# A fused attention and feed-forward layer: one turn of x in stage T put a product later, attention's first scores taken out of the scalar engine earlier, first rows of x loaded in stage U

## What was changed

In T: the first turn for unit 3 (made while unit 2 is multiplied) stands behind the first product and no more ahead of it; the root for unit 3's normalisation is taken behind the eviction of product 12 and ahead of the fourth turn, with its reciprocal on VectorE one step sooner; the last weight rows' high halves (`w_high_sums(e, 3)`) and their store go out one unit later, and the early loads of U's weights move by one unit; in units 1 and 2 an eviction and the turn beside it change places. In U: for the last block the two absolute values and the two exponentials of B's first items are issued between the snapshots, not behind them; the y operand of B's second visit is loaded as soon as U's last product is done. For B: the first two rows of x have buffers of their own and are loaded while U runs; rows 2 and 3 are loaded at B's start, and GpSimd adds bo one row ahead.

```diff
@@ a_sync @@
-            if 1 <= u <= 5:
-                u_load_early(e, u - 1)
+            if 2 <= u <= 6:
+                u_load_early(e, u - 2)
 ...
-            if u == 0:
+            if u == 1:
                 w_store(e, 3)
@@ a_tensor @@
-            turns = (3, 4, 5, 6) if u == 0 else (2, 3, 4, 5) if u == 1 else (0, 2, 4, 5)
+            turns = ((3, 4, 5, 6), (2, 3, 4, 5), (1, 2, 4, 5))[u] if u < 3 else (0, 2, 4, 5)
@@ a_vector @@
                 for i in (2, 3):
                     a_ycombine(e, u + 1, i)
                     a_ylow(e, u + 1, i)
-                if u + 2 < NU:
-                    a_stats2(e, u + 3)
+                    if i == (2 if u == 1 else 3) and u + 2 < NU:
+                        a_stats2(e, u + 3)
@@ a_scalar @@
         a_norm(e, 3)
-        w_high_sums(e, 3)
         a_tevict(e, 7)
         a_thigh(e, 3)
         for u in range(1, NU):
             n = 8 * u
             more = u + 1 < NU
-            if more and u >= 2:
+            if more and u >= 3:
                 turn(u + 1, 0)
             a_tevict(e, n)
+            if more and u in (1, 2):
+                turn(u + 1, 0)
             a_tevict(e, n + 1)
             a_thigh(e, n // 2)
-            if more and u == 1:
-                turn(u + 1, 0)
 ...
             a_tevict(e, n + 4)
+            if u == 1:
+                a_root(e, u + 3)
             if more:
                 turn(u + 1, 3)
             if u + 2 < NU:
-                a_root(e, u + 3)
+                if u > 1:
+                    a_root(e, u + 3)
                 a_norm(e, u + 3)
             a_tevict(e, n + 5)
+            if u == 1:
+                w_high_sums(e, 3)
@@ u_sync @@
                 b_load_t(e, 0)
                 b_load_t(e, 1)
+                load_xrow(e, 0)
+                load_xrow(e, 1)
 ...
+                if n == 2 * NU - 1:
+                    e.wait_ge(s_up, 14 * NU)
+                    b_load_y(e, 1)
                 e.wait_ge(s_ul, n + 1)
@@ u_scalar @@
+        def snapshot(n, k):
+            e.wait_ge(s_up, 7 * n + k + 1)
+            if n >= 2 and k == 0:
+                e.wait_ge(s_ue, 4 * (n - 1))
+            e.copy(usnap[n % 2].ap()[:, k * 512:(k + 1) * 512],
+                   ubank(n)[(1, 2, 1)[k]].ap()).then_inc(s_us, 1)
+
+        for n in range(2 * NU - 1):
+            for k in range(3):
+                snapshot(n, k)
             if n > 0:
                 high(n - 1)
-        for n in range(2):
-            b_absolute(e, n)
-            b_exponential(e, n)
-        high(2 * NU - 1)
+        n = 2 * NU - 1
+        e.wait_ge(s_ue, 4 * n)
+        b_absolute(e, 0)
+        b_absolute(e, 1)
+        snapshot(n, 0)
+        b_exponential(e, 0)
+        snapshot(n, 1)
+        b_exponential(e, 1)
+        snapshot(n, 2)
+        high(n - 1)
+        high(n)
@@ stage B @@
+    xfe = [at("xfe0", 203, 1024, F32), at("xfe1", 207, 1024, F32)]
+
+    def xrow(f):
+        return xfe[f] if f < 2 else xfin[f % 2]
+
+    def load_xrow(e, f):
+        e.dma_start(out=xrow(f).ap(), in_=xr3[block_of[f]]).then_inc(s_xf[f % 2], 16)
@@ b_sync @@
-        e.wait_ge(s_up, 14 * NU)
         e.wait_ge(s_ust[0], 64)
         e.wait_ge(s_ust[1], 64)
-        b_load_y(e, 1)
         b_load_u(e, 1)
-        load_x(0)
-        load_x(1)
+        for f in (2, 3):
+            e.wait_ge(s_xf[f % 2], 16)
+            load_xrow(e, f)
 ...
-            if n in finish and finish[n] + 2 < NBLK:
+            if n in finish and 4 <= finish[n] + 2 < NBLK:
                 e.wait_ge(s_fin, finish[n] + 1)
-                load_x(finish[n] + 2)
+                load_xrow(e, finish[n] + 2)
@@ b_gpsimd @@
+        def add_bias(f):
+            e.wait_ge(s_xf[f % 2], 16 * (f // 2 + 1))
+            e.tensor_tensor(xrow(f).ap(), xrow(f).ap(), bo_row.ap(),
+                            op=OP.add).then_inc(s_xb, 1)
+
+        add_bias(0)
         for n in range(NI):
 ...
             if n in finish:
                 f = finish[n]
-                e.wait_ge(s_xf[f % 2], 16 * (f // 2 + 1))
-                e.tensor_tensor(xfin[f % 2].ap(), xfin[f % 2].ap(), bo_row.ap(),
-                                op=OP.add).then_inc(s_xb, 1)
+                if f + 1 < NBLK:
+                    add_bias(f + 1)
                 e.wait_ge(s_fin, f + 1)
```

More of the change, by code:

```diff
@@ L1112, in b_sync @@
     def b_sync(e):
-        def load_x(f):
-            e.dma_start(out=xfin[f % 2].ap(), in_=xr3[block_of[f]]).then_inc(s_xf[f % 2], 16)
-        e.wait_ge(s_up, 14 * NU)
         e.wait_ge(s_ust[0], 64)
         e.wait_ge(s_ust[1], 64)
-        b_load_y(e, 1)
         b_load_u(e, 1)
-        load_x(0)
-        load_x(1)
+        for f in (2, 3):
+            e.wait_ge(s_xf[f % 2], 16)
+            load_xrow(e, f)
         for n in range(NI):
@@ L1335, in update @@
                 o = b_o.ap()[:, s * 1024:(s + 1) * 1024]
-                e.scalar_tensor_tensor(o, o, b_li.ap()[:, s:s + 1], xfin[f % 2].ap(),
+                e.scalar_tensor_tensor(o, o, b_li.ap()[:, s:s + 1], xrow(f).ap(),
                                        op0=OP.mult, op1=OP.add).then_inc(s_fin, 1)
```

## What the kernel has to compute

```python
x = L0_attn_x                                   # (8, 4096, 1024)
h = layernorm(x)
q, k, v = h @ Wq.T + bq, h @ Wk.T + bk, h @ Wv.T + bv
scores = q @ k.T / sqrt(1024)
scores = where(causal, abs(scores), -inf)       # scores * sign(scores)
x = x + softmax(scores) @ v @ Wo.T + bo
h = layernorm(x); hp = h shifted by one row
r = sigmoid((mu_r*h + (1-mu_r)*hp) @ W_r)
k = square(relu((mu_k*h + (1-mu_k)*hp) @ W_k))
x = x + r * (k @ W_v)
```

## The kernel as it stood

| | |
|---|---|
| time, median of 3 runs | 3280.7 us (3274.46 to 3282.2) |
| profiled execution, its own time / span of its slowest core | 3303.24 us / 3301.7 us (core 3) |
| spans of cores 0 to 5 | 3291.6 to 3301.7 us, granted clock 0.984 to 0.985 |
| spans of cores 6, 7 | 3272.2, 3264.6 us, granted clock 0.994, 0.993 |
| TensorE busy (core 3) | 3234.1 us, 98% of the span |
| VectorE / ScalarE / GpSimd busy | 1515.9 / 1066.2 / 441.4 us |
| chain that ended last | PE 89%, DVE 3%, DMA 2%, ACT 2% |
| stage T (u = 1 on) / U / B starts, core 3 | about 235 / 540 / 899 us |

### Its profile

One profiled execution on the slowest core, in us unless ns is written; L12 is line 12 of the kernel. 1 busy time (PEld: TensorE's weight loads), 2 busy tenths in 40 slices (PEclk: granted clock), 3 DMA queues, 4 the chain that ended last, 5 costly groups with the idle time before them and its releaser, 6 DMA issues.

```text
span 3301.7 us, 43020 instructions; the slowest of 8 cores (3264.6 to 3301.7 us)
## 1 busy us (share of the span) xinstructions
PE 3234.1 (98%) x15754; PEld 1552.1 (47%) x15754; DVE 1515.9 (46%) x2316; ACT 1066.2 (32%) x1688; POOL 441.4 (13%) x241
## 2 busy tenths in 40 slices
PE   7998999999979999999999999999999999999999
PEld 3444444444444554544544544544444444444444
DVE  6586554111233433434443333344655535666564
ACT  3355444212211222212221222234466633333322
POOL 7410000122222101102020012000100000000000
PEclk9999889999989999999999999999999999999999
DMA  5346565364554343415324333442653353333231
GB/s 163 115 144 203 154 207 175 101 218 140 152 174 134 103 134 115 138 52 175 125 91 136 125 112 112 134 158 88 218 184 147 118 186 143 115 111 132 102 115 64
DMA packets 138957, 455.40 MB, mean 138 GB/s; under 512 B 12032, under 2 KB 12288, under 8 KB 133504
## 3 DMA queue, kind: packets, MB, share of 16 engines
q1 hardware_dynamic: 120128, 383.45, 36.4%
q0 software_dynamic: 18624, 69.21, 5.6%
HBM read 292.18 MB, written 160.43 MB: 137 GB/s over the span
## 4 chain that ended last, share of the span: by engine, by line
PE 89%; DVE 3%; DMA 2%; ACT 2%; issue 1%; DVEq 1%; POOL 1%; SPq 0%; ACTq 0%; POOLq 0%
PE ps L503 9%; PE ps L506 9%; PE ps L505 9%; PE ps L1197 7%; PE ps L1195 7%; PE ps L1196 7%; PE ps L1231 7%; PE ps L1232 7%; PE ps L1233 7%; PE ps L1563 3%; PE ps L1564 3%; PE ps L1562 3%; PE ps L631 3%; PE ps L632 3%; PE ps L633 3%; PE ps L1208 2%
## 5 line engine op out<-in xcount | busy, mean ns | idle before, releaser
L1195 PE MATMUL ps<-yk,tk 128*128 128x512 bf16 (+2 forms) x1216 | 422.2, 352 | 7.6 <-DMA yk<-yops 7.6
L1196 PE MATMUL ps<-yk,tk 128*128 128x512 bf16 (+2 forms) x1216 | 422.2, 352 | 0.0
L1197 PE MATMUL ps<-yk,tk 128*128 128x512 bf16 (+2 forms) x1216 | 421.5, 352 | 0.0
L1232 PE MATMUL ps<-uk,b_ph 128*128 128x512 bf16 x1056 | 401.5, 380 | 0.0
L1231 PE MATMUL ps<-uk,b_ph 128*128 128x512 bf16 x1056 | 401.4, 380 | 0.0
L1233 PE MATMUL ps<-uk,b_pl 128*128 128x512 bf16 x1056 | 401.3, 380 | 0.0
L1263 ACT ACTIVATE b_a<-ps,c_q 128x512 f32<-128x512 f32 (+3 forms) x144 | 93.9, 652 | 878.7 <-PE ps L1197 878.7
L1252 DVE TENSOR_SCALAR_CACHE_REDUCE b_js<-b_a,b_nm 128x512 f32<-128x512 f32 (+1 forms) x112 | 78.8, 703 | 432.0 <-ACT b_a L1263 429.9
L1327 DVE SCALAR_TENSOR_TENSOR b_o<-b_o,b_al,ps 128x512 f32<-128x512 f32 x224 | 164.9, 745 | 182.6 <-PE ps L1233 181.9
L631 PE MATMUL ps<-yt,mrow 128*128 128x512 bf16 x512 | 206.1, 402 | 3.0 <-DVE yt L695 3.0
L632 PE MATMUL ps<-yt,mrow 128*128 128x512 bf16 x512 | 205.7, 402 | 0.0
(11 more groups left out here) (176 smaller groups left out, 5350.4 us busy)
## 6 DMA issues: line engine op xcount, KB each, us to landing
yk<-yops SPq DMA_DIRECT2D x92, 512.0 KB, 7.4
uk<-uops SPq DMA_DIRECT2D x92, 512.0 KB, 7.5
yops<-yt SPq DMA_DIRECT2D x32, 1024.0 KB, 8.9
yl<-yops SPq DMA_DIRECT2D x42, 512.0 KB, 11.1
xin<-x SPq DMA_DIRECT2D x32, 512.0 KB, 10.2
tops<-tout SPq DMA_DIRECT2D x32, 512.0 KB, 5.8
uops<-uout SPq DMA_DIRECT2D x16, 1024.0 KB, 6.3
tk<-tops SPq DMA_DIRECT2D x16, 1024.0 KB, 12.6
```

What stands on the lines that cost most here:

```text
L1195: e.matmul(out, th, yh, start=cc == 0, stop=False, skip_group_check=True)
L1196: e.matmul(out, th, yl_, start=False, stop=False, skip_group_check=True)
L1197: t = e.matmul(out, tl, yh, start=False, stop=cc == 7, skip_group_check=True)
L1232: e.matmul(out, ph[:, ks], ul, start=False, stop=False)
```

## Measured

Run time went down by 0.95%.

| | before | after |
|---|---|---|
| time | 3278.4 us (median of 4, 3274.46 to 3282.2) | 3245.55 and 3246.63 us |
| ratio | | 0.9905, 95% interval 0.9887 to 0.9922 |
| profiled execution, spans by core | 3264.6 to 3301.7 us | 3235.5 to 3244.0 us |
| granted clock by core | 0.984 to 0.985 (0 to 5), 0.994, 0.993 (6, 7) | 0.997 to 0.998 |

The kernel is about 31 us (0.95%) faster. Here and in all experiments, executions in which one die ran at a lower clock than the other are left out; of the changed kernel these were two (3421.6 and 3477.7 us).

A forecast was written before the change was run, and what follows sets the result against it. TensorE, busy for 98% of the span, was taken as the bound, so only its idle time and clock could give. 6.5 + 6.9 + 21, about 34 us off 3280.7, gave 3246 us, between 3226 and 3260.

The forecast's parts named there:

- stage T: Ahead of unit 2's first product: of an 8.3 us wait for normalised x, about 6.5 us go.
- U's last block: End of U: VectorE's sums no longer late, 4.4 us go, and matmuls behind at clock 0.50 halve, 2.5 us more.
- the start of B: B's first items: 16 of 17.8 us of waits for y's load and b_p go, plus 5 us for slow matmuls.
- up to 26 us more: Stage T, 320 to 460 us: shorter wait may spare the stretch at clock 0.81, in executions that have it.
- more such stretches: Slow stretch at 0.81 in more executions or again in B, costing 30 us and more, 3281 us or above; slower 0.02.

## Looking back

### Why the prediction was right, and where one of its steps was wrong

The prediction said 3246 us, 34 us less than before: 6.5 from stage T, 6.9 from U's last block, 21 from the start of B. The kernel took 3245.6 and 3246.6 us. But the kernel before took 3276 to 3278 us (medians) in the runs beside it and not 3280.7, so the gain was 31 us. The term for T was not there, the other two gave 29.0 us in place of 27.9, and the baseline stood lower: that the time came out to within 1 us is luck. The 2 us between 29.0 and 31 lie within the interval.

**The main cause.** The gain comes from idle time of TensorE that was taken away at the end of stage U and the start of stage B, with the matmuls at half clock behind each piece. The stretch from the end of T to the end of the span took 2698.3 us before (2698.6 with T's changes alone) and 2669.3 us after. Up to 1000 us, which holds the whole turn from U to B, TensorE was idle in it for 21.4 us before (mean of eight cores; 19.5 with T's changes alone) and for 0.5 us after; the rest of the 29 us is matmuls that no longer run at half clock. With the changes to U and B alone, T untouched, the kernel ran at 0.9914 of the time before, the full change at 0.9905, with overlapping intervals (0.9900 to 0.9928, 0.9887 to 0.9922). With T's changes alone it ran at 0.9995 (0.9984 to 1.0005).

**U's last block: right.** The prediction priced VectorE's late sum at 4.4 us of idle time and 2.5 us for the 5 us of matmuls behind it at half clock, 6.9 in all. Putting ScalarE's old order back cost 6.4 us (2675.7 against 2669.3 us from the end of T on), with the wait at 4.35 us and a granted clock of 0.54 in the 5 us after it, half clock but for its last part. Half clock is 1.2 GHz of 2.4. By the Trainium skill, "TensorE: Matmul & The Clock Gate", section "What's actually happening", the array's clock is cut to half when it has been idle and activity brings it back; the traces agree, at 0.54 behind this gap of 4.35 us and at 0.50 behind one of 7.7 us with x's loads put back to B's start.

What ScalarE's early start changed can be read from its own timeline in the changed kernel (core 2), where the absolute values and the first exponential now stand between U's snapshots:

```profile
851.76 0.69 ACT L1285 ACTIVATE b_a<-ps,c_q 128x512 f32<-128x512 f32 x1 [13.16 <-PE ps L1219]
853.10 0.37 ACT L1285 ACTIVATE b_a<-ps,c_q 128x128 f32<-128x128 f32 x1 [0.65 <-PE ps L1219]
855.74 0.58 ACT L995 COPY usnap<-ps 128x512 f32<-128x512 f32 x1 [2.27 <-PE ps L506]
856.34 1.28 ACT L1298 ACT_TABLE_LOAD   x1
857.64 0.72 ACT L1298 ACTIVATE b_p<-b_a,b_nm 128x512 f32<-128x512 f32 x1
```

VectorE's maxima are done by 854.2 us and its first sum for U starts at 863.5 us, as soon as its product is there. In the kernel before (core 3) the second maximum began only at 891.8 us, and the first sum behind it at 892.0.

**The start of B: right in kind, a little small.** The prediction counted 16 us of 17.8 us of waits for y's load and for x, and 5 us of slow matmuls, 21. With U's 6.4 taken from the 29.0 us behind T, 22.6 us are left. Putting y's load back to B's start cost 7.4 us (mean of eight cores): on four of them TensorE waited 6.7 to 7.1 us for it, on the other four 3.8 to 3.9. The prediction read its 7.6 us on a core of the slower kind. Putting the loads of the first rows of x back cost 17.4 us from the end of T on, or 16.7 us of the time (3262.8 against 3246.1 us): GpSimd waits 14.3 us for x, its sum holds VectorE, VectorE the next maximum, ScalarE the next exponential, TensorE the next transpose, twice, for 7.7 and 3.0 us on the core that was slowest, and the matmuls behind run at 0.50 and 0.66. That is the largest single part of the change. The three parts put back one at a time cost 31.2 us, and together they gave 29.0: the wait for y had hidden a part of the wait for x, whose two waits sum to 11.4 us (mean of eight cores) with x's loads alone put back and to 10.2 in the kernel before.

**Stage T: the failed step.** The prediction took the 8.3 us wait for normalised x ahead of unit 2's first product (read on core 3, where TensorE went idle at 290.3 us and not at 290.1) for a cost, allowed 1 to 3 us to stay, and booked 6.5 us. The first half held: the wait fell to 2.2 us. But the time did not follow. Unit 2's first product starts at 291.3 us with T's changes and at 299.9 with T untouched (means of eight cores; the 1.9 us turn now stands behind it), but unit 3's first product at 346.9 and 346.7 us, and T ended at a mean of 570.4 us in both. So all of the gain was lost within unit 2. The two timelines of ScalarE, on cores that did not have the slow stretch described below, show why. Before (core 7):

```profile
300.86 0.43 SPq L550 DMA_DIRECT2D yops<-yt  x1
...
308.60 1.90 ACT L723 CAST yt<-ytmp 128x2048 bf16<-128x2048 f32 x1 [6.25 <-DMA yops<-yt]
...
339.82 4.63 ACT L671 ACTIVATE xin<-xin,nmri,rinv 128x1024 f32<-128x1024 f32 x4 [2.62 <-DVE nmri L655]
```

After (core 7) the same three events stand at 302.70, 311.48 and 341.82 us. The buffer for unit 3's y is free only when unit 1's y is stored, and the last quarter of that store is issued behind the store of T's output item 6. Nothing in the change moves that store forward; it even slips by 1.8 us. So unit 3's turn, and through it unit 4's normalisation, come no sooner. TensorE, early at unit 2's start, waits for them instead, in the changed kernel on core 7:

```profile
292.36 0.38 PE L631 MATMUL ps<-yt,mrow 128*128 128x512 bf16 x1 [2.23 <-DVE yt L695]
...
325.13 1.55 PE L593 MATMUL ps<-c_idf,xin 128*128 128x128 f32 x8 [3.12 <-ACT ytmp L710]
...
346.71 1.94 PE L593 MATMUL ps<-c_idf,xin 128*128 128x128 f32 x8 [3.25 <-ACT xin L671]
```

With unit 1's last store issued ahead of the output's (at 278.7 in place of 302.7 us), on top of the change, the write started at 305.1 us, unit 4's normalisation at 335.5 us, and T ended at a mean of 566.0 us, 4.4 us earlier; the time was 3241.4 to 3243.8 us. This shows the store as what held the chain. The profile before had the evidence: a wait of ScalarE for that store of 6.3 to 7.9 us, ended at 308 to 311 us on all eight cores. It cost nothing there, as taking TensorE's own wait away changed nothing.

**The slow stretch.** Six of the eight cores in the profile before ran at a granted clock of 0.81 from about 306 to 467 us, behind the 8.3 us wait. The prediction left open up to 26 us more if the shorter wait spared that stretch, and feared more such stretches, 3281 us or above, on the other side. Neither shows in the times that are compared. The stretch occurred in one profiled execution of the kernel before; in the 22 others of the same kernel that are compared every core had a mean clock of 0.992 or more, where the stretch gives 0.985. The kernel with T untouched and only U and B changed, with the 8.3 us wait in full, had all cores at 0.997 to 0.998, and in the profile before itself cores 6 and 7 waited 8.2 and 8.6 us and had no such stretch. The window of core 6 (length; busy us of PE, PEld, DVE, ACT, POOL; PEclk; DMA share; GB/s):

```profile
320.00:460.00 140.00, 136.07 (x676) 67.02 (x674) 91.92 (x141) 74.64 (x88) 0.00 (x0) 1.00 0.65 201
```

So the wait does not suffice to bring the stretch about, and the timed gain owes nothing to it; what does bring it about is not settled.

### What to carry to other kernels

A wait of the bounding engine is worth its length only if the next link of the chain that feeds it is early too: move the engine forward on paper by the wait's length and look which of its later inputs (here a buffer that a store sets free, written 19 us further on) would then come last. Such an input shows in the profile as idle time of an engine off the path, which seems free. Where two waits follow one another closely, the first hides a part of the second, so single parts put back cost more in sum (31.2 us) than the whole gives (29.0 us). And a gap in TensorE's work costs more than its length, here 1.4 to 1.5 times: of idle time, 4.4 us in front of U's last products cost 6.4, 5.4 us for y's load cost 7.4, and 11.6 us for x's rows cost 17.4 (means of eight cores).

### What the runs showed of the hardware that was not expected

**Cores in pairs.** In every profile without the stretch at 0.81, of each two neighbouring cores one ends T 4 to 7 us after the other, and either can be the late one: 568.3/573.4, 573.7/567.0, 566.9/572.8, 567.5/573.4 us (cores 0/1 to 6/7, full change). Behind T the eight cores of the full change agree within 2.2 us. T is the stage whose chain waits for transfers, by ScalarE's waits of 5.9 to 8.0 us for y's store; the metric takes the late core. With y's load put back to B's start, the same split came again: the four cores late in T waited 6.7 to 7.1 us for it, the others 3.8 to 3.9. By the Trainium skill, "HBM Reference", section "Specifications (TRN2)", the two cores of a domain share its bandwidth. That fits the pairs, but no run here put one core of a pair alone, so the cause is argued and not shown.

**A small VectorE instruction held by GpSimd.** In the changed kernel GpSimd's split of the last weight rows fell on VectorE's last instruction for the queries (core 7):

```profile
296.40 4.70 POOL L343 TENSOR_TENSOR wout<-wtmp,wout 128x2048 bf16<-128x2048 f32 x1 [79.20 <-ACT wout L354]
...
297.25 3.88 DVE L683 TENSOR_SCALAR c_q<-c_q,c_ec 128x4 f32<-128x4 f32 x1
```

It took 3.88 us in place of 0.23 and ended with GpSimd's; it took 3.9 us on all eight cores of every profile that has T's changes. VectorE's subtraction for the output item whose store precedes y's begins right behind it, at 301.05 us on core 7 against 299.19 before, and the store slipped by the same 1.8 us. No run put the split back to its old place, so what this costs T is not measured. In the kernel before the same was seen at U's end, where the addition of the mask (two inputs from SBUF) took 3.66 us beside GpSimd's 4.07 us split, and 0.29 us for the next item (core 3):

```profile
883.94 4.07 POOL L1000 TENSOR_TENSOR uout<-utmp,uout 128x2048 bf16<-128x2048 f32 x1 [20.58 <-ACT uout L978]
884.49 3.66 DVE L1246 TENSOR_TENSOR b_a<-b_a,c_mask 128x128 f32<-128x128 f32 x1 [16.66 <-ACT b_a L1263]
...
891.46 0.29 DVE L1246 TENSOR_TENSOR b_a<-b_a,c_mask 128x128 f32<-128x128 f32 x1 [2.54 <-ACT b_a L1263]
```

That GpSimd held the mask's addition is read from the overlap; the changed order of ScalarE takes this away as well, and no run separates the two. By the Trainium skill, "SBUF — State Buffer", section "Who interferes with whom", a VectorE instruction with two SBUF inputs contends with a GpSimd instruction that reads SBUF; the mask's addition agrees, 3.66 us against 0.29.

**A third clock figure.** The slow stretch of the profile before stood at 0.81 for some 161 us on cores 0 to 5, and from 320 to 460 us TensorE was busy all the time. By the Trainium skill, "TensorE: Matmul & The Clock Gate", section "Seeing it yourself", a peak-current limit can hold a whole die at 81.2% while dense matmuls last. The size agrees with 0.81; that it takes the whole die does not, since cores 4 and 5 stood at 0.81 and cores 6 and 7 of the same die at 1.00 from 320 to 460 us. On all six it ended at 467 to 468 us, with TensorE as busy behind it as in it.
